# No zero matmuls behind the first products, two quads of tile 1 turned after the last table, and the last tile's copies shared anew

## The chip, the cores and the metric

The kernel runs on one NeuronCore of a Trainium2 chip. The metric is the time of one execution on the device, in microseconds (us): the median of three runs. The kernel of before took 114.93 us (114.39 to 115.38).

## What is computed

A recommendation tower for 512 samples. Each sample has a dense vector `r_bottom_output` (128 numbers) and 26 ids, each of which picks a row of 128 numbers from its own table. The 27 vectors are multiplied with one another, and the 351 products of different vectors go with the dense vector through three layers:

```python
e = stack([tbl_f[ids[:, f]] for f in range(26)], axis=1)     # 512 x 26 x 128
all_emb = concatenate([bottom[:, None, :], e], axis=1)       # 512 x 27 x 128
z = einsum('bfd,bgd->bfg', all_emb, all_emb)[:, triu(k=1)]   # 512 x 351
h = concatenate([z, bottom], axis=1)                         # 512 x 479
h = relu(h @ W_top1 + b_top1)                                # 512 x 512
h = relu(h @ W_top2 + b_top2)                                # 512 x 256
y = h @ W_top3                                               # 512 x 1
```

## The kernel before, in words

The 512 samples are four tiles of 128. The dimension of 128 has to lie on the partitions for the products, in `embT` (128 partitions, sample, slot), and the 26 tables get there in two ways.

**Ten tables of 1000 rows by one-hot products** (o0 to o9 in the written order). The whole table is loaded (`raw`). ScalarE makes its upper half of the digits (`hi`, L632), VectorE the rest (`lo`, L550). TensorE spreads the table's 512 ids over the partitions (`spread_ids`, L447), ScalarE copies them from PSUM in two versions (`less`, L621 and L622), VectorE compares them with row numbers and gives the one-hot matrix (`pick`, L545, four pieces of a table), and TensorE multiplies: 16 matmuls of 512 columns (L369, L371), two `pick` halves and two digit halves to each piece. The result, 128 x 512 in one PSUM bank, is copied to `embT` (L519): for tables always by ScalarE. `spread_ids(k)` waits until `less(k-2)` is done, as two PSUM banks take turns.

**Sixteen tables by gathers.** GpSimd issues 64 indirect DMAs in a fixed order (L324), 16 for each tile, four to a *quad*. `q13` is quad 3 of tile 1; TensorE turns it (four transposes, L357) once its four gathers have landed, and ScalarE or VectorE (those named in `QUADS_BY_DVE`) copies it to `embT`.

**A tile's products** (g0 to g3, `gram`, L388): 64 small matmuls in fp32, of which the trace has 128 records, into four PSUM banks. They wait for every table, for the tile's own quads and for the copies of the products of the tile before. 40 small copies (L528, `move_pair`) then bring the 351 products to `pairs`: VectorE takes samples' quarter 1 and 0, ScalarE quarters 2 and 3, and in tiles 0 to 2 ScalarE also takes the last piece of quarter 1, so 19 to 21. In tile 3 it is 20 to 20, and ScalarE does the four ReLUs of tile 2's first layer (L638) after ten of its copies.

**The layers**: a00 to a23 are the four parts of the first layer of tiles 0 to 2 (L395, L399), b0 to b2 the second (L425), c0 to c2 the third (L432); zt, zh, z1 and z2 are the last tile's, and the third layer of it (L500) comes last.

All engines walk one written list, `ORDER` (L111 to L115); each does its own part of every step, in that order. f0, between q21 and g1, is 16 matmuls of zeros (`fill`, L439). The turned blocks use the PSUM banks in turn (`BANK`, L138): up to `FIRST_FILL`, the number of steps up to the last table, all six banks, after it banks 0 and 1, since the products take the other four. A turn waits until the block that lay in its bank before is copied (`BEFORE`, L139).

Of the kernel before, what the change touches and what calls it, by code (L numbers as in the profile page):

```python
# [25 lines left out]
TILES = B // P  # L26
LAST = TILES - 1
# [9 lines left out]
ONEHOT = 10  # L37
# [2 lines left out]
SPLITS = 3  # L40
AHEAD = 2
WARM = (4, 8)
FILL = 16
ONEHOT_TABLES = [f for f in range(NTAB) if VOCAB[f] == TROWS][:ONEHOT]
GATHER_TABLES = [f for f in range(NTAB) if f not in ONEHOT_TABLES]

# [44 lines left out]
PLACED = []  # L91
# [8 lines left out]
def pair_place(a, b):  # L100
# [8 lines left out]


ORDER = """  # L111
    o0 o1 q00 o2 q01 o3 q02 o4 r0 q03 o5 q10 o6 q11 o7 q12 o8 q13 o9
    q20 g0 q21 f0 g1 q22 q23 a00 a01 a02 a03 g2 q30 q31 b0 a10 a11 a12 a13 q32 c0 b1
    a20 q33 a21 c1 g3 a22 a23 zt b2 zh z1 z2 c2
"""  # L115


# [19 lines left out]
FIRST_FILL = max(n for n, (step, t, i) in enumerate(TURNS) if step == "onehot" or t == 0) + 1  # L137
BANK = [(n + TURN_BANKS) % (TURN_BANKS + GRAM_BANKS) if n < FIRST_FILL else n % TURN_BANKS for n in range(len(TURNS))]  # L138
BEFORE = [max((m for m in range(n) if BANK[m] == BANK[n]), default=None) for n in range(len(TURNS))]  # L139
QUADS_BY_DVE = ("q20", "q22", "q30", "q32", "q33")  # L140
BY_DVE = [step == "quad" and f"q{t}{i}" in QUADS_BY_DVE for step, t, i in TURNS]


DVE_SAMPLES, ACT_SAMPLES = (0, 1), (2, 3)
DVE_OF_1 = [len(PLACED) - (t < LAST) for t in range(TILES)]


def moved(samples, tiles):

    handed = min(tiles, LAST)  # L150
    return tiles * len(samples) * len(PLACED) + (handed if samples == ACT_SAMPLES else -handed)


def turn(step, t, i):
# [8 lines left out]
def build(nc, bottom, ids, ids_onehot, tables, w1_pairs, w1_bottom, b1, w2, b2, w3, out):  # L163
    ctx = ExitStack()
    with ctx:
# [6 lines left out]
        def sem(name):  # L172
            return ctx.enter_context(nc.semaphore(name))
# [34 lines left out]
        h2_ps = ps("h2_ps", [P, 4, P])  # L208
# [34 lines left out]
        s_pairD = sem("s_pairD")  # L243
        s_pairA = sem("s_pairA")
# [95 lines left out]
        def _(pe):  # L340
# [36 lines left out]
            def gram(t):  # L377
                wait_turns(pe, max(last_turn(t), FIRST_FILL - 1))
                pe.wait_ge(s_pad, t + 1)
                if t:  # L380
                    pe.wait_ge(s_pairD, moved(DVE_SAMPLES, t))
                    pe.wait_ge(s_pairA, moved(ACT_SAMPLES, t))
                for m in range(PRODUCTS):
                    b0 = t * P + m * PACK
                    at = m % IN_BANK * PAIR * NF
                    for left in (0, PAIR):
                        two = embT[:, b0 + left:b0 + left + PAIR, :]
                        last = nc.tensor.matmul(  # L388
                            gram_ps[left * SLOT:left * SLOT + PAIR_ROWS, m // IN_BANK, at:at + PAIR * NF],
                            two.rearrange("p b s -> p (b s)")[:, 0:PAIR_ROWS], two[:, :, 0:NF], start=True, stop=True)  # L390
                last.then_inc(s_gram, 1)
# [11 lines left out]
            def layer1(t, n):  # L403
                if n == 0:
                    if t == 0:
                        pe.wait_ge(s_w1, 16 * (PAIR_CHUNKS + 2))
                    pe.wait_ge(s_pairD, moved(DVE_SAMPLES, t + 1))
                    pe.wait_ge(s_pairA, moved(ACT_SAMPLES, t + 1))
                    if t:
                        pe.wait_ge(s_h1, N1 * t)  # L410
                layer1_bottom(h1_ps[:, n, :], t, n)
                last = layer1_pairs(h1_ps[:, n, :], t, n)
                if n == N1 - 1:
                    last.then_inc(s_h1mm, 1)
# [22 lines left out]
            def fill(bank, times):  # L437
                for _ in range(times):
                    nc.tensor.matmul(bank.rearrange("p n b -> p (n b)"), zeros[:, 0:P], zeros[:], start=True, stop=True)  # L439
# [4 lines left out]
            def spread_ids(k):  # L444
                if k >= 2:
                    pe.wait_ge(s_less, k - 1)
                nc.tensor.matmul(idb_ps[k % 2], sel[:, k, :], idval[:], start=True, stop=True).then_inc(s_idmm, 1)  # L447
# [7 lines left out]
            for step, t, i in STEPS:  # L455
                if step == "bottom":
                    turn_bottom(turn(step, t, i))
                if step == "onehot":
                    if i % 2 == 0 and i + AHEAD < ONEHOT:
                        spread_ids(i + AHEAD)  # L460
                        spread_ids(i + AHEAD + 1)
                    onehot(turn(step, t, i), i)
                if step == "quad":
                    turn_quad(turn(step, t, i), t, i)
                if step == "gram":
                    gram(t)
                if step == "fill":
                    fill(h2_ps[:, :, :], FILL)
                if step == "layer1":
                    layer1(t, i)  # L470
                if step == "layer2":
                    layer2(t)
                if step == "layer3":
                    layer3(t)
                if step == "last_turned_bottom":
                    wait_turns(pe, len(TURNS) - 1)
                    for n in range(TURN_BANKS):
                        layer1_bottom(last1[n], t, n)
                if step == "last_h1_bottom":
                    pe.wait_ge(s_h1, N1 * t)  # L480
                    layer1_bottom(last1[2], t, 2)
                if step == "last_layer1":

                    pe.wait_ge(s_pairD, moved(DVE_SAMPLES, TILES))
                    pe.wait_ge(s_pairA, moved(ACT_SAMPLES, TILES))
                    layer1_bottom(last1[3], t, 3)
                    for n in range(N1):
                        layer1_pairs(last1[n], t, n).then_inc(s_last1mm, 1)
                if step == "last_layer2":
                    for k in range(N1):  # L490
                        pe.wait_ge(s_last1A if k % 2 else s_last1D, k // 2 + 1)
                        for n in range(N2):
                            last = nc.tensor.matmul(last2[n], w2s[:, k, n * P:(n + 1) * P], h1[:, t % 2, k, :],  # L493
                                                    start=(k == 0), stop=(k == N1 - 1))
                            if k == N1 - 1:
                                last.then_inc(s_last2mm, 1)
                if step == "last_layer3":
                    for k in range(N2):
                        pe.wait_ge(s_last2A if k % 2 else s_last2D, 1)
                        last = nc.tensor.matmul(last3, w3s[:, k:k + 1], h2[:, t % 2, k, :],  # L500
                                                start=(k == 0), stop=(k == N2 - 1))
                    last.then_inc(s_ymm, 1)
# [32 lines left out]
        def _(dve):  # L535
# [33 lines left out]
            for step, t, i in STEPS:  # L569
# [6 lines left out]
                if step in ("bottom", "onehot", "quad"):  # L576
                    n = turn(step, t, i)
# [3 lines left out]
                if step == "gram":  # L581
                    if t == 0:
                        for later in range(1, TILES):
                            pad(later)
                        dve.wait_ge(s_clear, PAIR_CHUNKS)
                    dve.wait_ge(s_gram, t + 1)
                    before = moved(DVE_SAMPLES, t)
                    for s, first in ((1, before), (0, before + DVE_OF_1[t])):
                        for n in range(DVE_OF_1[t] if s else len(PLACED)):
                            if PLACED[n][3] is not None:  # L590
                                dve.wait_ge(s_pairD, first + PLACED[n][3] + 1)
                            move_pair(nc.vector.tensor_copy, t, n, s, s_pairD)
                if step == "layer3" and t < LAST - 1:
                    dve.wait_ge(s_ymm, t + 1)
                    nc.vector.tensor_copy(y_place(t), h2_ps[0:1, N2, :].rearrange("o (s m) -> o s m", s=PACK)).then_inc(s_y, 1)
# [14 lines left out]
        def _(act):  # L610
# [36 lines left out]
            for step, t, i in STEPS:  # L647
# [3 lines left out]
                if step in ("bottom", "onehot", "quad"):  # L651
                    n = turn(step, t, i)
# [3 lines left out]
                if step == "gram":  # L656
                    if t == 0:
                        act.wait_ge(s_clear, PAIR_CHUNKS)
                    act.wait_ge(s_gram, t + 1)
                    before = moved(ACT_SAMPLES, t)  # L660
                    for n in range(len(PLACED)):
                        if t == LAST and n == len(PLACED) // 2:
                            relu1(t - 1)
                        for k, s in enumerate(ACT_SAMPLES):
                            if PLACED[n][3] is not None:
                                act.wait_ge(s_pairA, before + PLACED[n][3] * len(ACT_SAMPLES) + k + 1)
                            move_pair(nc.scalar.copy, t, n, s, s_pairA)
                    for n in range(DVE_OF_1[t], len(PLACED)):
                        act.wait_ge(s_pairD, moved(DVE_SAMPLES, t) + DVE_OF_1[t])
                        move_pair(nc.scalar.copy, t, n, 1, s_pairA)  # L670
                if step == "layer1" and i == N1 - 1 and t < LAST - 1:
                    relu1(t)
                if step == "layer2":
# [58 lines left out]
```

## Time and profile before

| | |
|---|---|
| median of three runs | 114.93 us (114.39 to 115.38) |
| the profiled execution's own time | 114.85 us |
| its span, first to last instruction | 113.0 us |
| TensorE busy | 101.4 us, 90% of the span |
| VectorE, ScalarE, GpSimd busy | 72.2, 67.9, 66.2 us |
| granted TensorE clock | 1.00 over the span |

The span is 1.85 us shorter than the execution's time. Start times below are counted from the span's start. The ends of matmuls are modelled and overlap the next one, so the pace of TensorE is read from start to start. A time of a step is known from its place in the written order.

### The profile page before, as it was taken

How to read it: one execution, taken by the hardware profiler on the slowest of the kernel's cores; microseconds unless marked ns; L12 is line 12 of the kernel's file. 1: busy time of each engine (PE TensorE's matmuls, PEld its weight loads, DVE VectorE, ACT ScalarE, POOL GpSimd, SP SyncE). 2: the span in 40 equal slices, each digit the busy share in tenths (PEclk: the TensorE clock that was granted, in tenths of full speed). 3: DMA queues.
4: the chain of work that ended last, by engine and by line, in shares of the span. 5: the costliest groups of instructions: out<-in, count | busy, mean ns of one | idle time of the engine just before them, and what ended most of it. 6: DMA issues, size and time to landing. Idle time of an engine off the chain costs nothing.

```text
span 113.0 us, 2560 instructions
## 1 busy us (share of the span) xinstructions
PE 101.4 (90%) x1018; PEld 82.4 (73%) x1018; DVE 72.2 (64%) x150; ACT 67.9 (60%) x161; POOL 66.2 (59%) x71
## 2 busy tenths in 40 slices
PE   5999999999999999978879588959999799957992
PEld 1327877886887887855865288949999699957991
DVE  5995997997978799960568604870785221485121
ACT  5556789598599878261229904992799120499212
POOL 2777777777778777777677767777777000000000
PEclk9999999999999999999999999999999999999999
DMA  1699999999372343545119221211121000000000
GB/s 34 194 247 236 245 244 239 223 223 229 94 215 80 109 109 92 129 112 190 52 46 242 60 52 52 70 46 52 52 70 46 23 0 6 0 0 0 6 0 1
DMA packets 5993, 11.65 MB, mean 103 GB/s; under 512 B 2042, under 2 KB 3054, under 8 KB 5982
## 3 DMA queue, kind: packets, MB, share of 16 engines
q1 hardware_dynamic: 3914, 7.28, 24.6%
q0 software_dynamic: 2048, 4.20, 15.0%
q8 instruction: 8, 0.13, 0.5%
q10 hardware_dynamic: 20, 0.02, 0.1%
q14 instruction: 3, 0.02, 0.1%
HBM read 11.49 MB, written 0.00 MB: 102 GB/s over the span
## 4 chain that ended last, share of the span: by engine, by line
POOL 34%; PE 31%; issue 12%; DVE 11%; ACT 6%; DMA 4%; DVEq 0%
POOL emb L324 34%; PE work_ps L388 13%; DVE pairs L528 10%; PE h_ps L399 6%; ACT pairs L528 5%; PE h_ps L425 3%; PE work_ps L399 2%; PE work_ps L357 2%; DMA emb<-in_tbl,idx 2%; DMA idx<-in_ids 2%; PE work_ps L493 2%; DVE embT L519 1%; PE h_ps L395 1%; ACT h L638 1%; PE h_ps L432 1%
## 5 line engine op out<-in xcount | busy, mean ns | idle before, releaser
L324 POOL DMA_INDIRECT emb<-in_tbl,idx x64 | 65.4, 1021 | 20.7 <-issue 19.2
L528 ACT COPY pairs<-work_ps 27x128 f32<-27x128 f32 (+7 forms) x83 | 21.2, 256 | 19.3 <-PE work_ps L388 17.4
L369 PE MATMUL work_ps<-pick,hi 125*128 125x512 f32 x80 | 32.1, 401 | 0.0
L545 DVE TENSOR_SCALAR pick<-idb,rowid 125x1024 fp32r<-125x1024 f32 x40 | 28.9, 762 | 4.7 <-PE work_ps L371 4.7
L528 DVE COPY pairs<-work_ps 27x128 f32<-27x128 f32 (+7 forms) x77 | 21.5, 279 | 15.3 <-PE work_ps L388 13.0
L371 PE MATMUL work_ps<-pick,lo 125*128 125x512 f32 x80 | 31.2, 390 | 0.0
L519 ACT COPY embT<-work_ps 128x512 f32<-128x512 f32 x22 | 19.1, 941 | 10.7 <-PE work_ps L371 10.4
L369 PEld LDWEIGHTS work_ps<-pick,hi 125*128 125x128 f32 x80 | 15.0, 188 | 4.2 <-issue 1.3
L388 PE MATMUL work_ps<-embT 128*59 128x54 f32 x512 | 14.9, 218 | 3.4 <-DVE pairs L528 1.4
L388 PEld LDWEIGHTS work_ps<-embT 128*59 128x59 f32 x512 | 14.3, 134 | 4.5 <-issue 3.1
L371 PEld LDWEIGHTS work_ps<-pick,lo 125*128 125x128 f32 x80 | 15.1, 188 | 2.9
L399 PE MATMUL h_ps<-pairs,w1p 128*128 128x128 f32 x104 | 13.7, 275 | 0.0
L632 ACT CAST hi<-raw 125x1024 fp32r<-125x1024 f32 (+1 forms) x11 | 10.8, 985 | 3.4 <-DMA raw<-in_tbl 3.3
L399 PEld LDWEIGHTS h_ps<-pairs,w1p 128*128 128x128 f32 x104 | 12.7, 192 | 0.0
L550 DVE TENSOR_TENSOR lo<-raw,hi 125x1024 fp32r<-125x1024 f32 (+1 forms) x11 | 12.3, 1118 | 0.0
L357 PE MATMUL work_ps<-ident,emb 128*128 128x128 f32 x64 | 9.5, 276 | 2.2 <-DMA emb<-in_tbl,idx 2.2
L357 PEld LDWEIGHTS work_ps<-ident,emb 128*128 128x128 f32 x64 | 7.3, 141 | 4.2 <-issue 3.4
L519 DVE COPY embT<-work_ps 128x512 f32<-128x512 f32 x5 | 3.6, 714 | 9.9 <-PE work_ps L357 9.8
L425 PE MATMUL h_ps<-h,w2s 128*128 128x128 f32 x48 | 6.0, 279 | 1.8 <-ACT h L638 1.1
L425 PEld LDWEIGHTS h_ps<-h,w2s 128*128 128x128 f32 x48 | 5.6, 192 | 2.2 <-ACT h L638 2.2
L621 ACT COPY idb<-h_ps 125x512 f32<-125x512 f32 x10 | 6.0, 599 | 1.0 <-PE h_ps L447 1.0
L439 PE MATMUL work_ps<-zeros 128*128 128x512 bf16 x12 | 5.5, 628 | 1.2 <-DVE zeros L556 1.2
(45 smaller groups left out, 62.1 us busy)
## 6 DMA issues: line engine op xcount, KB each, us to landing
raw<-in_tbl SPq DMA_DIRECT2D x9, 448.0 KB
emb<-in_tbl,idx POOLq DMA_INDIRECT x64, 3.5
w1p<-in_w_pairs SPq DMA_DIRECT2D x4, 256.0 KB, 3.5
w2s<-in_w SPq DMA_DIRECT2D x1, 512.0 KB
raw<-in_tbl SPq DMA_DIRECT2D x9, 52.0 KB
raw<-in_tbl SPq DMA_DIRECT2D x2, 224.0 KB
bot<-in_bottom SPq DMA_DIRECT2D x1, 256.0 KB, 8.6
w1b<-in_w_bottom SPq DMA_DIRECT2D x1, 256.0 KB, 3.6
```

Of the source, the lines that this page charges most:

```text
L324: pool.indirect_dma_start(emb[:, t % 2, slot - FIRST_GATHERED, :], None, tables[f], bass.IndirectOffsetOnAxis(ap=idx[:, t, f:f + 1], axis= ...
L357: last = nc.tensor.transpose(work_ps[:, BANK[n], k, :], emb[:, t % 2, slot - FIRST_GATHERED, :], ident[:])
L369: nc.tensor.matmul(acc, hi[:, k % SPLITS, chunk, :], pick[:, c, half, :], start=(c + half == 0), stop=False)
L371: last = nc.tensor.matmul(acc, lo[:, k % SPLITS, chunk, :], pick[:, c, half, :], start=False, stop=(chunk == CHUNKS - 1))
L388: last = nc.tensor.matmul(gram_ps[left * SLOT:left * SLOT + PAIR_ROWS, m // IN_BANK, at:at + PAIR * NF], two.rearrange("p b s -> p (b s)") ...
L399: last = nc.tensor.matmul(acc, w1p[:, c, n * P:(n + 1) * P], pairs[:, c, t * P:(t + 1) * P], start=False, stop=(c == PAIR_CHUNKS - 1))
L425: last = nc.tensor.matmul(h2_ps[:, n, :], w2s[:, k, n * P:(n + 1) * P], h1[:, t % 2, k, :], start=(k == 0), stop=(k == N1 - 1))
L519: copy(dst, src).then_inc(done, 1)
L528: copy(dst.rearrange("p g (k m) -> p g k m", k=BANKS), src.rearrange("p k m g -> p g k m")).then_inc(done, 1)
L545: nc.vector.tensor_scalar(pick[:, c], idb[:, k % IDBS], rowid[:, c:c + 1], None, ALU.is_equal).then_inc(s_pick, 1)
L550: nc.vector.tensor_tensor(split_chunks(lo[:, k % SPLITS], k, step), split_chunks(raw[:, k % RAWS], k, step), split_chunks(hi[:, k % SPLITS ...
L632: nc.scalar.copy(split_chunks(hi[:, k % SPLITS], k, step), split_chunks(raw[:, k % RAWS], k, step)).then_inc(s_hi, 1)
```

## The change

Four things change. (1) The written order: q12 and q13 go behind o9, q20 behind g0; f0 is gone, with its zeros; b0 goes ahead of q31, q23 behind a02, and c1 ahead of q33. As `FIRST_FILL` is now 17 and not 19, q12 is turned in bank 1 and q13 in bank 0, in which o9 lies, so q13 waits for the copy of o9. (2) q12 is copied by VectorE. (3) The spreads of ids, which came in pairs ahead of o0, o2, o4 and o6, come now as spread 2 ahead of o0, pairs ahead of o1, o3 and o5, and spread 9 ahead of o7. (4) In the last tile VectorE takes 21 copies and ScalarE 19; ScalarE goes through quarter 2 and then quarter 3, where it took them by turns, and does the four ReLUs after 12 copies and not after 10.

```diff
-FILL = 16
+FILLS = ()
@@
 ORDER = """
-    o0 o1 q00 o2 q01 o3 q02 o4 r0 q03 o5 q10 o6 q11 o7 q12 o8 q13 o9
-    q20 g0 q21 f0 g1 q22 q23 a00 a01 a02 a03 g2 q30 q31 b0 a10 a11 a12 a13 q32 c0 b1
-    a20 q33 a21 c1 g3 a22 a23 zt b2 zh z1 z2 c2
+    o0 o1 q00 o2 q01 o3 q02 o4 r0 q03 o5 q10 o6 q11 o7 o8 o9
+    q12 q13 g0 q20 q21 g1 q22 a00 a01 a02 q23 a03 g2 q30 b0 q31 a10 a11 a12 a13 q32 c0 b1
+    a20 c1 q33 a21 g3 a22 a23 zt b2 zh z1 z2 c2
 """
@@
-QUADS_BY_DVE = ("q20", "q22", "q30", "q32", "q33")
+QUADS_BY_DVE = ("q12", "q20", "q22", "q30", "q32", "q33")
@@
+def share_pieces(t):
+    last = len(PLACED) - 1
+    dve = [(s, n) for s in (1, 0) for n in range(len(PLACED))]
+    if t < LAST:
+        dve.remove((1, last))
+        return dve, [(s, n) for n in range(len(PLACED)) for s in (2, 3)] + [(1, last)]
+    act = [(s, n) for s in (2, 3) for n in range(len(PLACED))]
+    act.remove((2, last))
+    return dve + [(2, last)], act
+
+BY_ENGINE = [share_pieces(t) for t in range(TILES)]
+DVE, SCALAR = 0, 1
+RELU_AFTER = 12
@@ TensorE, a step "onehot"
-                    if i % 2 == 0 and i + AHEAD < ONEHOT:
-                        spread_ids(i + AHEAD)
-                        spread_ids(i + AHEAD + 1)
+                    if i == 0:
+                        spread_ids(AHEAD)
+                    if i % 2:
+                        for k in range(i + AHEAD, min(i + AHEAD + 2, ONEHOT)):
+                            spread_ids(k)
                     onehot(turn(step, t, i), i)
@@ VectorE, a step "gram"
-                    for s, first in ((1, before), (0, before + DVE_OF_1[t])):
-                        for n in range(DVE_OF_1[t] if s else len(PLACED)):
-                            if PLACED[n][3] is not None:
-                                dve.wait_ge(s_pairD, first + PLACED[n][3] + 1)
-                            move_pair(nc.vector.tensor_copy, t, n, s, s_pairD)
+                    for k, (s, n) in enumerate(BY_ENGINE[t][DVE]):
+                        if s not in (0, 1):
+                            dve.wait_ge(s_pairA, moved_of(SCALAR, t, s))
+                        elif PLACED[n][3] is not None:
+                            dve.wait_ge(s_pairD, moved(DVE, t) + BY_ENGINE[t][DVE].index((s, PLACED[n][3])) + 1)
+                        move_pair(nc.vector.tensor_copy, t, n, s, s_pairD)
@@ ScalarE, a step "gram"
-                    for n in range(len(PLACED)):
-                        if t == LAST and n == len(PLACED) // 2:
+                    for k, (s, n) in enumerate(BY_ENGINE[t][SCALAR]):
+                        if t == LAST and k == RELU_AFTER:
                             relu1(t - 1)
...
```

## Rows read from the trace of the kernel before

**Rows 1.** The page, chain that ended last, share of the span by engine
```profile
POOL 34%; PE 31%; issue 12%; DVE 11%; ACT 6%; DMA 4%; DVEq 0%
```
**Rows 2.** Windows: us, busy us (x instructions) of PE, PEld, DVE, ACT, POOL, granted clock, DMA
```profile
9.09:53.10 44.01, 43.42 (x203) 34.34 (x202) 35.94 (x46) 32.28 (x44) 34.26 (x33) 1.00 0.69 173
```
**Rows 3.** Timeline of GpSimd: start us, us, what; last gathers of q20 and q33
```profile
51.49 0.95 POOL L324 DMA_INDIRECT emb<-in_tbl,idx  x1 [0.30 <-issue]
...
86.51 0.95 POOL L324 DMA_INDIRECT emb<-in_tbl,idx  x1 [0.30 <-issue]
```
**Rows 4.** Timeline of TensorE from o9's turn to g1: start us, us, what [idle before]
```profile
48.99 0.63 PE L357 MATMUL work_ps<-ident,emb 128*128 128x128 f32 x4 [0.59 <-DMA emb<-in_tbl,idx]
...
54.11 0.63 PE L357 MATMUL work_ps<-ident,emb 128*128 128x128 f32 x4 [0.86 <-DMA emb<-in_tbl,idx]
54.67 3.68 PE L388 MATMUL work_ps<-embT 128*59 128x54 f32 x128
59.13 0.63 PE L357 MATMUL work_ps<-ident,emb 128*128 128x128 f32 x4 [0.79 <-DMA emb<-in_tbl,idx]
59.60 3.62 PE L439 MATMUL h_ps<-zeros 128*128 128x512 bf16 x16
64.59 2.81 PE L388 MATMUL work_ps<-embT 128*59 128x54 f32 x96 [1.38 <-DVE pairs L528]
68.16 1.08 PE L388 MATMUL work_ps<-embT 128*59 128x54 f32 x32 [0.76 <-issue]
```
**Rows 5.** Timeline of TensorE up to o0
```profile
4.15 3.59 PE L439 MATMUL work_ps<-zeros 128*128 128x512 bf16 x8
7.68 0.57 PE L447 MATMUL h_ps<-idval,sel 10*125 10x512 f32 x1
8.67 0.49 PE L447 MATMUL h_ps<-idval,sel 10*125 10x512 f32 x1 [0.43 <-ACT idb L622]
9.09 0.50 PE L369 MATMUL work_ps<-pick,hi 125*128 125x512 f32 x1
```
**Rows 6.** Timeline of ScalarE: ids of tables 1 and 2 copied
```profile
8.02 0.60 ACT L622 ACTIVATE idb<-h_ps 125x512 f32<-125x512 f32 x1
...
11.14 0.61 ACT L622 ACTIVATE idb<-h_ps 125x512 f32<-125x512 f32 x1
```
**Rows 7.** Timeline of TensorE: q00, spreads 4 and 5, o2, q01, o3
```profile
16.48 0.60 PE L357 MATMUL work_ps<-ident,emb 128*128 128x128 f32 x4
17.01 0.72 PE L447 MATMUL h_ps<-idval,sel 10*125 10x512 f32 x2
17.67 0.51 PE L369 MATMUL work_ps<-pick,hi 125*128 125x512 f32 x1
...
21.43 0.60 PE L357 MATMUL work_ps<-ident,emb 128*128 128x128 f32 x4
21.78 0.48 PE L369 MATMUL work_ps<-pick,hi 125*128 125x512 f32 x1
```
**Rows 8.** Timeline of VectorE: last three one-hot pieces of o9
```profile
47.59 2.19 DVE L545 TENSOR_SCALAR pick<-idb,rowid 125x1024 fp32r<-125x1024 f32 x3
```
**Rows 9.** Timeline of ScalarE: the copy of o9
```profile
53.29 1.02 ACT L519 COPY embT<-work_ps 128x512 f32<-128x512 f32 x1 [2.93 <-PE work_ps L371]
```
**Rows 10.** Timelines of VectorE, ScalarE, TensorE: last tile's copies, b2, z1
```profile
97.39 6.19 DVE L528 COPY pairs<-work_ps 27x128 f32<-27x128 f32 x20 [3.25 <-PE work_ps L388]
...
101.33 2.80 ACT L528 COPY pairs<-work_ps 20x128 f32<-20x128 f32 x10
...
101.36 2.05 PE L425 MATMUL h_ps<-h,w2s 128*128 128x128 f32 x16 [1.15 <-ACT h L638]
...
104.28 0.46 PE L395 MATMUL work_ps<-botT,w1b 128*128 128x128 f32 x2 [0.64 <-ACT pairs L528]
```
**Rows 11.** Windows, columns as in Rows 2: behind TensorE's last matmul
```profile
111.06:113.00 1.94, 0.00 (x1) 0.00 (x0) 0.36 (x1) 0.00 (x0) 0.00 (x0) 1.00 0.00 1
113.00:115.00 2.00, 0.00 (x0) 0.00 (x0) 0.00 (x0) 0.00 (x0) 0.00 (x0) 0.67 0.00 0
```

More of the change, by code:

```diff
@@ L139, with moved, moved_of @@
 BEFORE = [max((m for m in range(n) if BANK[m] == BANK[n]), default=None) for n in range(len(TURNS))]
-QUADS_BY_DVE = ("q20", "q22", "q30", "q32", "q33")
+QUADS_BY_DVE = ("q12", "q20", "q22", "q30", "q32", "q33")
 BY_DVE = [step == "quad" and f"q{t}{i}" in QUADS_BY_DVE for step, t, i in TURNS]
[L144 to L151, printed above, removed]
+def share_pieces(t):
[10 more added lines that the diff above has]
+RELU_AFTER = 12
+def moved(engine, tiles):
+    return sum(len(BY_ENGINE[t][engine]) for t in range(tiles))
+def moved_of(engine, t, s):
+    return moved(engine, t) + max(k for k, piece in enumerate(BY_ENGINE[t][engine]) if piece[0] == s) + 1
 def turn(step, t, i):
@@ L380, in gram @@
                 if t:
-                    pe.wait_ge(s_pairD, moved(DVE_SAMPLES, t))
-                    pe.wait_ge(s_pairA, moved(ACT_SAMPLES, t))
+                    pe.wait_ge(s_pairD, moved(DVE, t))
+                    pe.wait_ge(s_pairA, moved(SCALAR, t))
                 for m in range(PRODUCTS):
@@ L406, in layer1 @@
                         pe.wait_ge(s_w1, 16 * (PAIR_CHUNKS + 2))
-                    pe.wait_ge(s_pairD, moved(DVE_SAMPLES, t + 1))
-                    pe.wait_ge(s_pairA, moved(ACT_SAMPLES, t + 1))
+                    pe.wait_ge(s_pairD, moved(DVE, t + 1))
+                    pe.wait_ge(s_pairA, moved(SCALAR, t + 1))
                     if t:
@@ L467, in _ @@
                 if step == "fill":
-                    fill(h2_ps[:, :, :], FILL)
+                    fill(h2_ps[:, :, :], FILLS[i])
                 if step == "layer1":
@@ L482, in _ @@
                 if step == "last_layer1":
-                    pe.wait_ge(s_pairD, moved(DVE_SAMPLES, TILES))
-                    pe.wait_ge(s_pairA, moved(ACT_SAMPLES, TILES))
+                    pe.wait_ge(s_pairD, moved(DVE, TILES))
+                    pe.wait_ge(s_pairA, moved(SCALAR, TILES))
                     layer1_bottom(last1[3], t, 3)
@@ L586, in _ @@
                     dve.wait_ge(s_gram, t + 1)
-                    before = moved(DVE_SAMPLES, t)
-                    for s, first in ((1, before), (0, before + DVE_OF_1[t])):
-                        for n in range(DVE_OF_1[t] if s else len(PLACED)):
-                            if PLACED[n][3] is not None:
-                                dve.wait_ge(s_pairD, first + PLACED[n][3] + 1)
-                            move_pair(nc.vector.tensor_copy, t, n, s, s_pairD)
+                    for k, (s, n) in enumerate(BY_ENGINE[t][DVE]):
[4 more added lines that the diff above has]
+                        move_pair(nc.vector.tensor_copy, t, n, s, s_pairD)
                 if step == "layer3" and t < LAST - 1:
@@ L659, in _ @@
                     act.wait_ge(s_gram, t + 1)
-                    before = moved(ACT_SAMPLES, t)
-                    for n in range(len(PLACED)):
-                        if t == LAST and n == len(PLACED) // 2:
+                    for k, (s, n) in enumerate(BY_ENGINE[t][SCALAR]):
+                        if t == LAST and k == RELU_AFTER:
                             relu1(t - 1)
[L664 to L670, printed above, removed]
+                        if s not in (2, 3):
+                            act.wait_ge(s_pairD, moved_of(DVE, t, s))
+                        elif PLACED[n][3] is not None:
+                            act.wait_ge(s_pairA, moved(SCALAR, t) + BY_ENGINE[t][SCALAR].index((s, PLACED[n][3])) + 1)
+                        move_pair(nc.scalar.copy, t, n, s, s_pairA)
                 if step == "layer1" and i == N1 - 1 and t < LAST - 1:
```

## The prediction

> **What bounds the kernel now.** I read the page first. Its chain of waits names GpSimd for a third of the span [rows 1], but that is a chain that ends at one gather, so the next view is what TensorE does around it. The windows show that from the start of o0 to the end of o9 TensorE is busy for 43.42 of 44.01 us [rows 2]: these 44 us are TensorE's, and a step taken out of them moves all that follows. Then the timeline of TensorE from there on [rows 4]. q13 waits for its gather and starts at 48.99; o9 ends at 53.10 (its last matmul starts at 52.87, and the pace is 0.23); q20 waits for its gather (issued at 51.49 [rows 3], 2.5 us on its way), starts at 54.11, and g0 only then, at 54.67. From g0 to g1 TensorE waits for copies: g0's end at 58.35, 19 copies of VectorE at 0.31 each (6.19 for 20 in the last tile [rows 10]), g1 at 64.59. The 16 zeros, 59.60 to 63.22, lie wholly in that wait. After that the kernel runs as g1, 5.9 us of copies, g2, 14.07 us in which TensorE is nearly full, g3, copies, and the last tile's layers from 104.28 to the end.
>
> **The one-hot stretch.** Spread 3 waits for ScalarE's copy of table 1's ids, which ends at 8.62 [rows 6]: TensorE sits 0.43 us, starts it at 8.67, and o0 at 9.09 [rows 5]. In the new order only spread 2 stands ahead of o0. It starts at 7.68 and takes 0.42 as the other does, so o0 starts at 8.10, 0.99 earlier. Its operands are there: `pick` and `lo` of its first quarter are done by 7.04. Spreads 3 and 4 come behind o0, at 11.9. Spread 4 waits for table 2's ids, copied by 11.75 [rows 6], so just not late; this is the narrowest place. Spreads cost the same wherever a pair stands: q00 and a pair take 16.48 to 17.67, that is 1.19, a quad alone 0.35 [rows 7], so a pair is 0.84 and one alone about 0.50. The old loop had three pairs behind o0, the new one has three and a single: 0.50 lost. q12 leaves: 0.39 and 0.10 by which a table behind a quad is longer than one behind a table, 0.49. q13 leaves: 1.13 (48.24, o8's end, to 49.37) and 0.10, so 1.23, of which 0.75 was the wait for its gather [rows 4]. The first pair has no quad ahead of it, 0.06 gained. Sum 0.99 - 0.50 + 0.49 + 1.23 + 0.06 = 2.27: o9 ends at 50.8.
>
> Does another engine hold it? VectorE needs 4.03 us for a table (four pieces at 0.73 [rows 8] and 1.13 for `lo`), TensorE 3.63 for o8 and o9, which now have no quad between them. Counted on from o7 (start 39.7), `lo` of o9 is ready at 46.8 and o9 starts at 47.1; its last piece is ready at 49.0 and needed at 49.9. q11 is wanted at 38.9 and its last gather was issued at 35.55: the way of q20's took 2.5, which would do. These covers are 0.3 to 0.9 us thick; if they are gone, the stretch gives back what is missing. Bounds of the gain in this stretch: 1.2 (only the two quads and no start) and 2.4.
>
> **The start of g0.** ScalarE's copy of o9 begins 0.42 behind the start of its last matmul and takes 0.92 until the next thing can go [rows 9]. With the last matmul at 50.57 it is done at 51.9. q12 is turned in bank 1 meanwhile (its gather landed by 44.1) and copied by VectorE, with the three pads of 1.94 us behind it, done by 53.2 and not needed before g1. q13 sits in o9's bank: it starts at 52.0, 0.56 us, and g0 at 52.6. q13 in front of g0 costs 0.56 there, less than q20 did with its wait. Gain 54.67 - 52.60 = 2.07.
>
> **From g0 to g1.** g0 ends at 56.3, the 19 copies run from 56.4 to 62.3, g1 starts at 62.5, again 2.07 earlier. q20 follows g0 (landed at 53.98), q21 has its gather at 59.05 as before, as GpSimd's queue is not moved. Both are copied behind the products' copies and not waited for by g1. Zeros taken away: nothing in the sum, as they lay in the wait. What is left uncovered is the clock, see below. In g1 there is a stall of 0.76 us with no releaser at 67.40 [rows 4]; a change of the instruction stream could move or remove it. Bounds 0 and 0.76, taken as it is, since only g1 has it and g1 stays.
>
> **Behind g1.** g2 comes 5.87 us of copies and one quad's copy behind g1, and q22, a00 to a03 and q23 (5.4 us) still fit; q23 has gone back by three parts since its gather lands at 69.1 and g1's end is now 67.2. b0 ahead of q31 and c1 ahead of q33 change no amount of work between g2 and g3. q30 to q33 land by 74, 79, 84 and 89 (last issue 86.51, with the 2.5 on the way [rows 3]) and are wanted at 77.6, 80, 85 and 90.2: all there, the last by a microsecond. Nothing added, nothing gained: g3 at 91.7.
>
> **The last tile.** VectorE's copies end 6.19 behind their start, ScalarE's with the ReLUs 6.75. Now 21 at 0.31 are 6.50 and 19 at 0.28 with 1.14 are 6.46. z1 started 6.89 behind the copies' start [rows 10]; now 6.50 and 0.14 to TensorE: 6.64 to 6.67, since b2 would end at about the same time (its ReLUs are two copies, 0.56 us, later; it takes 1.9). Gain 0.22, bounds -0.3 (ScalarE's copies of one quarter at VectorE's pace of 0.31 and b2 in the way) and 0.3.
>
> **Sum.** 2.07 + 0.22 = 2.29 against the profiled execution's 114.85: 112.56. That execution stands 0.08 below the median of the three runs, so 112.6.
>
> **What the zeros may have held: the clock.** Two paces are in the trace. The first zeros go at 3.59 / 8 = 0.45 us or, start to start, 0.43 [rows 5], the half level of 1.2 GHz; those of f0 at 3.62 / 16 = 0.23 [rows 4], the full 2.4 GHz. TensorE's longest wait between is 1.4 us and the clock holds. Behind the last matmul, at 111.06, it still holds at 113.00, and the mean of the 2 us after that is 0.67 [rows 11], so it fell to half at about 113.7, after 2.6 us of nothing. The new kernel has two waits of this size in a row, 56.9 to 59.05 and 59.7 to 62.5, 2.2 and 2.8 us, with 0.6 us of transposes between them. No row shows whether such a pair brings the clock down.
> The Trainium skill (TensorE: Matmul & The Clock Gate, "HAM oscillation — how this bites in real kernels") tells of a kernel whose short bursts of matmuls between longer waits started each burst at half clock. By that rule g1 would start at half clock, and the rival below would be the forecast.
>
> **Rivals.**
> 1. *The clock falls in the copy wait and comes back inside g1.* For it: the fall after 2.6 us of nothing [rows 11]. Against: each wait has an end before or about there, with transposes between. Price: g1 is 3.65 us of work; half of it at half clock adds 1.8. Time 112.6 + 1.8 = 114.4, from 113.4 to 115.1. The layers' parts behind g1 are covered by its copies.
> 2. *The clock is down for the whole of g1*: slower than before. At the start the zeros ran at half pace without a break from 4.15 to 7.7 [rows 5], so the return can take as long as g1. Price 3.65, and 112.6 + 3.65 = 116.2. It decides from the point at which the added time passes 2.3 us, that is with over 60% of g1 at half clock.
> 3. *The early stretch doesn't come forward*: spread 4, `lo` or q11's gather is late, and only the quads' part stays (1.2 and 0.2). Time 113.4.
> 4. *The stall in g1 goes* with the zeros: 112.6 - 0.76 = 111.8. I count this within the forecast's range.
>
> **Chances.** Forecast (111.5 to 113.1) 0.46; rival 1 0.32; rival 2 0.11; rival 3 0.11. About 1%, 1.15 us, is what a measurement of this kernel can tell from no change. Faster than 113.8: nearly all of the forecast, a fifth of rival 1, most of rival 3: 0.59. Slower than 116.1: half of rival 2 and a little of rival 1: 0.08. Within: 0.33. The range, 111.4 to 115.5, takes in the forecast with the stall gone and rival 1; rival 2 is left out above.
>
> **What would show it.** o0 at 8.1 and o9's end at 50.8; q13 0.1 behind o9's copy; g0 at 52.6 and g1 at 62.5; g1's 128 records in 3.7 us plus at most one stall (at 5 us or more with a granted clock below 1.00 in that stretch, rival 1 or 2 holds); g3 at 91.7 with no wait for a gather ahead of q33; z1 6.65 behind the start of the last copies. The prediction is wrong if g1's start and end move by different amounts, or if TensorE shows waits in front of o1, o8 or o9.

## The result: 116.75 us in the first four executions, where 112.6 was forecast

The changed kernel took 116.75 us (four executions, 116.69 to 116.92) against 115.03 for the kernel before, a ratio of 1.016 (95% interval 1.011 to 1.021). The range had ended at 115.5. The profiled execution took 116.72 us, its span is 114.9 us. Medians and ranges below are of all executions; the ratios and their intervals leave out the ones far above the fastest of the same kernel, which for the changed kernel are mostly the ones with the longest half clock.

Two lines of the changed kernel's page differ from before: the granted clock in 40 slices is not full everywhere, and the chain of waits no longer follows GpSimd's gathers [rows 1] but TensorE.

```profile
PEclk9999999999999999999999657999999999999999
...
PE 80%; DVE 11%; ACT 5%; issue 2%; DVEq 0%
```

Next the timeline of TensorE of the changed kernel (start us, us, engine, line, what, count, idle time before and its releaser), at the start and from o9's last matmul to g1. Lines have moved: L464 is the spread, L386 and L388 the tables, L374 the quads, L405 the products, L456 the zeros and L547 the copies.

```profile
7.68 0.79 PE L464 MATMUL h_ps<-idval,sel 10*125 10x512 f32 x1
8.39 0.80 PE L386 MATMUL work_ps<-pick,hi 125*128 125x512 f32 x1
8.99 0.63 PE L388 MATMUL work_ps<-pick,lo 125*128 125x512 f32 x1
9.41 0.63 PE L386 MATMUL work_ps<-pick,hi 125*128 125x512 f32 x1
...
12.40 0.51 PE L388 MATMUL work_ps<-pick,lo 125*128 125x512 f32 x1
12.74 0.39 PE L386 MATMUL work_ps<-pick,hi 125*128 125x512 f32 x1
...
14.88 0.50 PE L386 MATMUL work_ps<-pick,hi 125*128 125x512 f32 x1
...
53.04 0.39 PE L388 MATMUL work_ps<-pick,lo 125*128 125x512 f32 x1
53.28 0.60 PE L374 MATMUL work_ps<-ident,emb 128*128 128x128 f32 x4
54.54 0.66 PE L374 MATMUL work_ps<-ident,emb 128*128 128x128 f32 x4 [0.66 <-ACT embT L538]
55.13 3.68 PE L405 MATMUL work_ps<-embT 128*59 128x54 f32 x128
58.74 1.09 PE L374 MATMUL work_ps<-ident,emb 128*128 128x128 f32 x8
65.04 6.23 PE L405 MATMUL work_ps<-embT 128*59 128x54 f32 x128 [5.21 <-DVE pairs L547]
```

What is to be seen: o0 starts at 8.39, but its matmuls come 0.43 us apart, the half pace, until about 12.6, where they fall to 0.23. The granted clock of the views reads 1.00 there all the same (the leftmost slices of the line above), so here and below the start is read from the pace, and a mean granted clock below 1.00 tells of a fall later on. And g1 takes 6.23 us where it took 4.65 with its stall before [rows 4], behind a wait of 5.21 us in one piece: q20 and q21 are turned back to back right behind g0 (one row of eight records). The windows of the same kernel give the clock of that stretch (us, busy us of PE, PEld, DVE, ACT, POOL, then the granted clock):

```profile
55.13:58.90 3.77, 3.77 (x130) 3.71 (x130) 1.34 (x3) 0.74 (x1) 2.85 (x4) 1.00 0.20 57
59.65:63.83 4.18, 0.18 (x2) 0.00 (x0) 3.78 (x14) 3.81 (x16) 3.26 (x4) 1.00 0.67 189
63.83:65.04 1.21, 0.00 (x0) 0.03 (x1) 1.08 (x5) 1.11 (x5) 0.91 (x2) 0.50 0.17 54
65.04:70.66 5.62, 5.62 (x113) 5.62 (x114) 0.49 (x1) 0.46 (x1) 4.10 (x6) 0.50 0.18 53
70.66:75.00 4.34, 4.34 (x55) 4.28 (x53) 3.34 (x12) 3.37 (x14) 3.43 (x4) 1.00 0.21 60
```

The clock is at its half level from 63.83, when TensorE had had nothing for 4 us, until 70.66, which is nearly all of g1.

Laid side by side, the two profiled executions differ by 1.88 us, as follows (each row from start to start).

| stretch | before | after | difference |
|---|---|---|---|
| to the start of o1 | 12.85 | 14.88 | +2.03 |
| o1 to o9's last matmul | 40.02 | 38.16 | -1.86 |
| from there to g0 | 1.80 | 2.09 | +0.29 |
| g0 to g1 | 9.92 | 9.91 | -0.01 |
| g1 to g2 | 11.39 | 12.96 | +1.57 |
| g2 to g3 | 17.68 | 17.83 | +0.15 |
| g3 to z1 | 10.62 | 10.40 | -0.22 |
| z1 to the end | 8.76 | 8.69 | -0.07 |

So the work that was taken out did go (1.86 and 0.22), and two places at half clock took more than that back. The 1.57 at g1 is the half clock less the stall of g1, which is gone. Whether the change makes both of them, or one comes with any kernel, the runs below had to tell. Theory G is that the zeros of f0 had held the clock over the wait ahead of g1. For the start there are two: theory S, that the new place of the spreads keeps the clock down, and rival L, that it differs between executions whatever the kernel is.

### The profile page after: what moved, and what is told of

Its sections match the earlier page's. It is cut to its first block, busy times and chain, and to the rows that moved or that the text cites. A ratio compares the mean times of both kernels' runs of the same rounds, so it can differ in the third digit from the quotient of the medians.

```text
span 114.9 us, 2528 instructions
## 1 busy us (share of the span) xinstructions
PE 102.3 (89%) x1002; PEld 85.1 (74%) x1002; DVE 73.8 (64%) x152; ACT 67.2 (58%) x159; POOL 65.2 (57%) x71
## 4 chain that ended last, share of the span: by engine, by line
PE 80%; DVE 11%; ACT 5%; issue 2%; DVEq 0%
PE work_ps L386 18%; PE work_ps L388 17%; PE work_ps L405 15%; DVE pairs L547 9%; PE h_ps L416 5%; PE h_ps L442 5%; PE work_ps L456 5%; PE work_ps L374 5%; PE h_ps L464 4%; ACT pairs L547 3%; PE work_ps L416 2%; PE work_ps L512 2%; PE h_ps L412 1%; DVE embT L538 1%; ACT h L657 1%
## 5 line engine op out<-in xcount | busy, mean ns | idle before, releaser
L341 POOL DMA_INDIRECT emb<-in_tbl,idx x64 | 64.3, 1005 | 20.7 <-issue 19.2
L547 DVE COPY pairs<-work_ps 27x128 f32<-27x128 f32 (+7 forms) x78 | 21.8, 279 | 18.2 <-PE work_ps L405 12.1
L386 PE MATMUL work_ps<-pick,hi 125*128 125x512 f32 x80 | 33.3, 416 | 0.0
L564 DVE TENSOR_SCALAR pick<-idb,rowid 125x1024 fp32r<-125x1024 f32 x40 | 29.4, 772 | 5.7 <-PE work_ps L388 5.5
L547 ACT COPY pairs<-work_ps 27x128 f32<-27x128 f32 (+7 forms) x82 | 21.0, 256 | 19.8 <-PE work_ps L405 15.1
L388 PE MATMUL work_ps<-pick,lo 125*128 125x512 f32 x80 | 32.3, 404 | 0.0
L538 ACT COPY embT<-work_ps 128x512 f32<-128x512 f32 x21 | 18.5, 942 | 13.3 <-PE work_ps L388 12.6
L405 PE MATMUL work_ps<-embT 128*59 128x54 f32 x512 | 17.3, 237 | 6.4 <-DVE pairs L547 5.2
L405 PEld LDWEIGHTS work_ps<-embT 128*59 128x59 f32 x512 | 16.8, 153 | 7.1 <-issue 5.6
L386 PEld LDWEIGHTS work_ps<-pick,hi 125*128 125x128 f32 x80 | 15.8, 198 | 5.0 <-issue 1.0
L388 PEld LDWEIGHTS work_ps<-pick,lo 125*128 125x128 f32 x80 | 15.8, 197 | 3.1
L374 PE MATMUL work_ps<-ident,emb 128*128 128x128 f32 x64 | 9.7, 277 | 0.7 <-ACT embT L538 0.7
L374 PEld LDWEIGHTS work_ps<-ident,emb 128*128 128x128 f32 x64 | 7.4, 141 | 2.1 <-ACT embT L538 0.9
L538 DVE COPY embT<-work_ps 128x512 f32<-128x512 f32 x6 | 4.3, 709 | 4.0 <-PE work_ps L374 3.9
L456 PE MATMUL work_ps<-zeros 128*128 128x512 bf16 x12 | 5.5, 630 | 1.2 <-DVE zeros L575 1.2
```

The lines of the kernel that those rows point to most:

```text
L341: pool.indirect_dma_start(emb[:, t % 2, slot - FIRST_GATHERED, :], None, tables[f], bass.IndirectOffsetOnAxis(ap=idx[:, t, f:f + 1], axis= ...
L374: last = nc.tensor.transpose(work_ps[:, BANK[n], k, :], emb[:, t % 2, slot - FIRST_GATHERED, :], ident[:])
L386: nc.tensor.matmul(acc, hi[:, k % SPLITS, chunk, :], pick[:, c, half, :], start=(c + half == 0), stop=False)
L388: last = nc.tensor.matmul(acc, lo[:, k % SPLITS, chunk, :], pick[:, c, half, :], start=False, stop=(chunk == CHUNKS - 1))
L405: last = nc.tensor.matmul(gram_ps[left * SLOT:left * SLOT + PAIR_ROWS, m // IN_BANK, at:at + PAIR * NF], two.rearrange("p b s -> p (b s)") ...
L538: copy(dst, src).then_inc(done, 1)
```

## The first four runs: each place by itself

**The changed kernel with the zeros back.**

```diff
-FILLS = ()
+FILLS = (16,)
-    q12 q13 g0 q20 q21 g1 ...
+    q12 q13 g0 q20 q21 f0 g1 ...
```

> The changed kernel with f0's 16 zeros back between q21 and g1. Theory G (the clock falls because TensorE has nothing for 5.2 us ahead of g1): the granted clock stays 1.00 from g0 to g2, g1 takes 4.4 us with its stall of 0.76 or 3.65 without, and the time goes from 116.75 to 115.0 (114.3 if the stall stays away). Rival R (the fall comes from something else in the new order, the zeros do not keep the clock): g1 stays at 6.2 us and the time at 116.7.

Measured: 113.5 us (112.8 to 114.2), 0.984 of before (0.977 to 0.991), so below both kernels, and 1.5 below what theory G had expected (the later runs say why: 116.75 was not the changed kernel's usual time). Its profiled execution is the best pair to the changed kernel's, since its start was just as late (o1 at 14.79 against 14.88, g1 at 65.05 against 65.04). TensorE's timeline of this run:

```profile
58.65 1.09 PE L374 MATMUL work_ps<-ident,emb 128*128 128x128 f32 x8
59.58 3.62 PE L456 MATMUL h_ps<-zeros 128*128 128x512 bf16 x16
65.05 3.68 PE L405 MATMUL work_ps<-embT 128*59 128x54 f32 x128 [1.85 <-DVE pairs L547]
```

Its windows:

```profile
63.30:65.05 1.75, 0.00 (x1) 0.04 (x1) 1.59 (x6) 1.63 (x6) 1.45 (x2) 1.00 0.30 75
65.05:68.73 3.68, 3.68 (x129) 3.62 (x130) 0.40 (x1) 0.37 (x1) 2.77 (x4) 1.00 0.20 57
```

g1 is 3.68 us at a clock of 1.00 and 6.23 without the zeros: 2.55 us, and the spans of the two executions differ by 2.54. That the zeros keep the clock is shown, and R is out. The 3.6 us of matmuls on zeros cost nothing and save 2.5.

**The kernel before without its zeros.**

```diff
-    q20 g0 q21 f0 g1 ...
+    q20 g0 q21 g1 ...
```

> The kernel of before without f0, nothing else. Theory G: g1 at half clock, 6.2 us, without the stall, so 1.8 us more: 116.8. Rival R: the zeros were not what kept the clock, the time stays at 115.0. If the clock comes back early within g1, 115.9.

Measured: 117.4 us (115.6 to 117.9), where before had 115.0. The ratio of 1.012 (0.999 to 1.025) does not show by itself that it is slower; the clock does: every one of the four executions had a mean granted clock of 0.97. In the profiled one it fell at 63.7, was at half when g1 began at 67.04 and came back at 70.50, and g1 took 5.25 us:

```profile
67.04:70.50 3.46, 3.46 (x70) 3.46 (x72) 0.00 (x0) 0.36 (x1) 2.55 (x4) 0.50 0.20 53
70.50:72.30 1.80, 1.80 (x65) 1.74 (x63) 0.00 (x0) 0.00 (x0) 1.25 (x2) 1.00 0.19 52
```

So losing the clock needs nothing of the new order, only the zeros gone. The size (about 2.4 between the medians) has the start in it: here o1 began at 16.3, although this kernel's start is that of before, word for word, with its o1 at 12.85.

**Before with the new spreads alone.**

```diff
-                    if i % 2 == 0 and i + AHEAD < ONEHOT:
-                        spread_ids(i + AHEAD)
-                        spread_ids(i + AHEAD + 1)
+                    if i == 0:
+                        spread_ids(AHEAD)
+                    if i % 2:
+                        for k in range(i + AHEAD, min(i + AHEAD + 2, ONEHOT)):
+                            spread_ids(k)
```

> The kernel of before with the spreads of ids ahead of odd tables alone. Theory S (the new start of the tables, with one spread and no wait ahead of o0, is itself why TensorE stays at half clock until 12.6 us, which costs o0 2 us): o0 starts at 8.4 and takes 5.8 us, full clock from 12.6, and the time is 115.4 to 115.8. Rival L (when the clock rises at the start differs from execution to execution, whatever the kernel): a rise anywhere from 7.5 to 12.7 and a time of 114.5 to 115.6, and the kernels of this call have different rises with the same start.

Measured: 114.6 us over ten executions (114.07 to 115.07), 0.997 of before (0.993 to 1.000). The profiled execution had the full clock from 6.9 us and o0 at 7.76, with the very start that had the half clock until 12.6 in the changed kernel. Theory S is out. By the prediction's steps the new spreads gain 0.55 (0.99 - 0.50 + 0.06). The medians differ by 0.4, but this trace gained only 0.24: o9's last matmul starts at 52.63 where it was 52.87. Its o0 was 1.33 earlier and its o1 only 0.23 (12.62 against 12.85), as the two spreads between them took 0.99 us where 0.84 was reckoned, and from o1 to o9's last matmul nothing was gained (40.01 against 40.02), where 0.34 was reckoned; 0.15 of that went to a longer wait for q13's gather (0.74 against 0.59).

**Before with the new written order, f0 kept.**

```diff
-    ... o7 q12 o8 q13 o9 q20 g0 q21 f0 g1 q22 q23 a00 ...
+    ... o7 o8 o9 q12 q13 g0 q20 q21 f0 g1 q22 a00 a01 a02 q23 a03 ...
-QUADS_BY_DVE = ("q20", ...)
+QUADS_BY_DVE = ("q12", "q20", ...)
```

> The kernel of before with the new written order and q12 copied by VectorE, but f0 kept, the old spreads and the old last tile. By the prediction's own steps for the quads (q12 and q13 out of the tables' stretch, q20 behind g0) o9 ends near 51.4, g0 starts near 53.3 and the time is 113.6. If what the stretch gives is lost again at the copy of o9 that q13 and g0 wait for, g0 is at 54.5 and the time 114.8. Theory S says the clock rises at 7.9 here as in the kernel of before; rival L says anywhere from 7.5 to 12.7.

Measured: 114.3 us (112.7 to 114.8), where 113.6 was expected; the ratio of 0.986 (0.974 to 0.998) comes from few executions. This one too had a late clock at the start (o1 at 14.80) and yet g0 at 55.11: from o1 to g0 it needs 40.3 us where before needed 41.8, the 1.5 that the prediction's steps for the quads come to. Its g1 has no stall (3.68 us). Counted from o1 the order gives what it should; counted from zero the start hides it.

## The next four: chance, and how much filling

**Both kernels once more.** Unedited, on another chip than the first four.

> The changed kernel once more, unedited, for where its clock rises at the start. Rival L (chance of the execution): the clock rises at another time than 12.6 us, anywhere from 7.5 to 16, and o0 takes 3.8 to 7 us by it; g1 still runs mostly at half clock, so the time stays from 115.5 to 117.5. Theory S (the new start does it): the rise is at 12.6 again within 0.5.

> The kernel of before once more, unedited. Rival L: the rise is not at 7.9 but anywhere from 7 to 16, and o1 starts at 12.85 plus half of the half-clocked time of o0. Theory S: at 7.9 again. In both g1 has its stall of about 0.76 us and a fetch of instructions inside it.

Measured, one execution each: the changed kernel took 113.23 us, the kernel before 115.50. It is the same program as the one with 116.75, 3.5 us faster, and far below the 115.5 to 117.5 that rival L had expected. TensorE's timeline of the changed kernel in this execution:

```profile
7.68 0.49 PE L464 MATMUL h_ps<-idval,sel 10*125 10x512 f32 x1
8.10 0.50 PE L386 MATMUL work_ps<-pick,hi 125*128 125x512 f32 x1
8.43 0.40 PE L388 MATMUL work_ps<-pick,lo 125*128 125x512 f32 x1
...
50.80 0.39 PE L388 MATMUL work_ps<-pick,lo 125*128 125x512 f32 x1
51.03 0.60 PE L374 MATMUL work_ps<-ident,emb 128*128 128x128 f32 x4
52.30 0.66 PE L374 MATMUL work_ps<-ident,emb 128*128 128x128 f32 x4 [0.66 <-ACT embT L538]
52.89 3.68 PE L405 MATMUL work_ps<-embT 128*59 128x54 f32 x128
56.49 1.24 PE L374 MATMUL work_ps<-ident,emb 128*128 128x128 f32 x8
62.81 4.99 PE L405 MATMUL work_ps<-embT 128*59 128x54 f32 x128 [5.07 <-DVE pairs L547]
```

Its windows from q21 on:

```profile
59.20:62.30 3.10, 0.00 (x0) 0.00 (x0) 2.79 (x11) 2.83 (x12) 2.19 (x4) 1.00 0.44 129
62.30:65.72 3.42, 2.91 (x59) 2.94 (x60) 0.96 (x2) 0.92 (x2) 2.57 (x3) 0.50 0.20 58
65.72:69.00 3.28, 3.28 (x86) 3.22 (x84) 1.07 (x4) 1.06 (x5) 2.61 (x3) 1.00 0.23 62
```

With the clock full from 7.7 us on, o0 starts at 8.10, o9's last matmul at 50.80, g0 at 52.89 and g1 at 62.81: the prediction had 8.10, 50.57, 52.60 and 62.5. The clock still falls in the wait, but it is back inside g1, which takes 4.99. And in the kernel before the clock fell in this execution in spite of f0: TensorE had 2.20 us of nothing behind the zeros, g1 began at 64.67 and the clock fell 0.37 us later, at 65.04. g1 took 5.24 us there:

```profile
62.60:65.04 2.44, 0.36 (x13) 0.40 (x15) 1.66 (x6) 2.27 (x8) 1.83 (x3) 1.00 0.22 59
65.04:68.46 3.42, 3.42 (x77) 3.42 (x74) 0.00 (x0) 0.10 (x1) 2.50 (x4) 0.50 0.13 40
```

Rival L holds for the start: one and the same kernel has it early and late. Over all profiled executions the clock rose at 12.4 us or later in four of the eight with the new start and in two of the four with the old one. The expected stall with a fetch inside g1 came in neither execution.

**Half the zeros.**

```diff
-FILLS = (16,)
+FILLS = (8,)
```

> The changed kernel with 8 zeros between q21 and g1 where 16 are known to keep the clock. TensorE then has nothing from about 61.5 to 65.0, 3.6 us. Theory G in its plain form (the clock falls on the length of the wait alone, as at the end of the kernel after 2.6 us): it falls, g1 takes 5 to 6.2 us in most executions and the time is 115 to 116. Rival: 8 are enough, g1 at 3.7 us, the time at 113.5 as with 16.

Measured: 113.4 us (112.6 to 113.7), 0.988 of before (0.982 to 0.995): as good as 16, and not the 115 to 116 of theory G in its plain form, that the length of the wait alone decides. Three of the four executions had a mean granted clock of 1.00. Whether they had the wait of 3.6 us behind the zeros is not shown: the profiled one had none, as q21 came late. In it the clock was down from 59.46 to 62.88, and fell ahead of the zeros, which start at 60.21; what came before was a thin stretch, with q20 and then 1.76 us of waiting for q21's gather:

```profile
57.20:59.46 2.26, 0.50 (x5) 0.32 (x4) 2.01 (x9) 2.06 (x9) 1.86 (x2) 1.00 0.71 165
59.46:62.88 3.42, 3.20 (x11) 1.32 (x9) 3.07 (x12) 3.13 (x13) 2.50 (x4) 0.50 0.48 139
62.88:66.00 3.12, 3.12 (x106) 2.86 (x104) 0.68 (x1) 0.62 (x1) 2.24 (x3) 1.00 0.20 50
```

The zeros ran at half pace there and the clock was back before g1. So zeros can help in two ways: they keep the clock, and where it is lost they take the half clock on themselves. The run also shows that transposes in a wait are no sure cover: the longest unbroken wait was 1.76 us, shorter than the 1.85 over which the clock had held behind 16 zeros.

**The start without a spread ahead of o0** (on the kernel with 16 zeros).

```diff
-                    if i == 0: spread_ids(AHEAD)
-                    if i % 2: (pairs)
+                    for k in {1: (2, 3), 2: (4,), 3: (5, 6), 5: (7, 8), 7: (9,)}.get(i, ()):
+                        spread_ids(k)
```

> The changed kernel with the 16 zeros back and no spread ahead of o0: the start's zeros run into o0, spreads 2 and 3 come ahead of o1, 4 alone ahead of o2, the rest as in the changed kernel. If the breaks around the ten-row spread at 7.7 us (0.7 us for one matmul) keep the clock at half for so long, it now rises by 11 us at the latest, o0 starts at 7.7, o1 by 13.2, and the time is 112.3 to 112.9, with less scatter than the 112.8 to 114.2 with the spread ahead. If the breaks do not matter, the rise is anywhere up to 16 as before and the one spread more in the stretch costs 0.4: 113.9.

Measured: 113.6 us over nine executions (112.9 to 114.6). The profiled execution had the clock from 7.9. The time does not differ from the 113.5 with the spread ahead, and lies nearer the 113.9 expected if the breaks do not matter; nothing firm on them follows.

## The last four, on one chip side by side

> The changed kernel, unedited, in five rounds beside the others of this call. Theory W (what the clock does depends on how the execution happens to stand to it, both at the start and in the wait ahead of g1, and the change has taken away the zeros that mostly keep it): granted clock below 1.00 in every execution, times spread from 113.2 to 117, median 115. Rival C (the first result was one chip's): the times stay at 113.2, a granted clock of 0.985 each time.

> The changed kernel with 16 zeros between q21 and g1, again, on the chip of the run above. Theory W: the clock stays 1.00 in most executions, times 112.0 to 114.2, median 113.3, and 1 to 2.5 us below the changed kernel on the same chip. Rival C: no more than 0.5 us below it.

> The changed kernel with 8 zeros behind q20, ahead of the wait for q21's gather, and 12 behind q21. In the run with 8 zeros behind q21 alone the clock fell at 59.5, in the thin stretch before q21, and in the second run of the kernel of before at 65.0, behind the zeros. If every wait of more than about 1.5 us has to be filled, the clock now stays 1.00 in all executions, g1 takes 3.7 or 4.7 us and the median is 112.9, at or below that with 16 zeros in one place. If the two places give nothing over one, it is the same 113.3. If 12 zeros end too late for g1 it is 0.3 worse.

> The changed kernel with 16 zeros between q21 and g1, and 12 instead of 8 zeros at the start ahead of spread 2, so that TensorE has full matmuls without a break from 4.2 to 9.3 us. If an unbroken stretch brings the clock up sooner, it is at full before o0 starts in nearly all executions, o0 takes 3.8 us from 8.5 to 9.5, and the time is 112.6 to 113.3 with less scatter. If the rise is as late as before (12 to 16 us), the later start of o0 is a loss of 1: 114.2.

The edits of the last two, on the changed kernel and on the one with 16 zeros:

```diff
-    g0 q20 q21 g1              # e12
+    g0 q20 f0 q21 f1 g1        # FILLS = (8, 12)
-WARM = (4, 8)                  # e9
+WARM = (4, 12)
```

| kernel | executions | median of all | lowest to highest | mean granted clock below 1.00 |
|---|---|---|---|---|
| before | 23 | 115.04 | 114.03 to 117.73 | 5 |
| changed, unedited | 13 | 115.29 | 113.43 to 116.90 | 13 |
| changed with 16 zeros | 6 | 113.62 | 112.54 to 114.34 | 1 |
| changed with 8 and 12 zeros | 6 | 113.70 | 112.89 to 114.32 | 0 |
| changed with 16 zeros, 12 at the start | 9 | 113.91 | 112.64 to 115.58 | 1 |

The ratio to before is 0.992 (0.988 to 0.996) for the changed kernel. With 16 zeros it is 0.986 (0.981 to 0.992), with two fills 0.988 (0.984 to 0.993), with the longer start 0.993 (0.989 to 0.997).

Theory W is borne out: over its 18 executions the changed kernel never once had a full clock, its times lie between 113.2 and 116.9, and the first four were from the upper end: 4 of these 13 were at 116.3 or more. Were executions drawn one by one from such a spread, four in a row up there would come about once in a hundred times ((4/13)^4). So the first four probably had something in common, and what that was, no run shows. Against before the changed kernel is here neither clearly faster nor slower; the 1.6% of the first comparison is no more its constant loss than the 0.8% here is its gain. With the zeros back it is faster than before by 1.5 us on the first chip and by 1.4 us here. Two fills are no better than one. The longer start showed no gain either, and its scatter of 3 us is the opposite of what was expected.

One thing came out beside it. The stall of 0.76 in g1 goes with a fetch of instructions. In the traces of DMA (queue: packets, MB, share) the kernel with 16 zeros, in its execution profiled here, fetches between 64 and 66 us:

```profile
q8 instruction: 1, 0.02, 3.7%
```

Its TensorE was in g1 then, and stalled:

```profile
63.53 2.81 PE L405 MATMUL work_ps<-embT 128*59 128x54 f32 x96 [1.59 <-DVE pairs L547]
67.10 1.08 PE L405 MATMUL work_ps<-embT 128*59 128x54 f32 x32 [0.76 <-issue]
```

The same kernel in its earlier execution had that fetch between 58.9 and 60.5, in the wait, and none from 64 to 68.4; its g1, shown above, has no stall. Every profiled execution at full clock fits: fetch started within g1 and a stall in the kernel before [rows 4], the one with new spreads, the one with 8 zeros, the one with the dense start; fetch in the wait and no stall in the four others. In the changed kernel the fetch fell inside g1 (66.7 us) and no stall followed; g1 at half clock uses its instructions up more slowly, which may be why, but this is not shown. The stall costs more than its 0.76: from g1 to g2 it took 11.39 us in the kernel with 16 zeros here, and 10.40 in its earlier execution without a stall. So it is a third thing, beside the clock at the start and at g1, by which equal kernels differ. Why the fetch comes early in one execution and late in another of the same kernel is open.

## Why the prediction was wrong, step by step

The profiled execution took 4.16 us more than the 112.56 of the sum. By the prediction's own terms 2.24 of them arose before o1 and 1.57 between g1 and g2; no other stretch missed by more than 0.23.

**The bound and the tables' stretch: right within 0.2.** TensorE was the bound. The prediction's terms put o1 at 12.64 (o0 at 8.10, its 3.76, and a pair of spreads with no quad ahead of it at 0.78) and so 37.9 us from there to the last matmul of o9; 38.16 were measured (38.17 in the second execution). The missing 0.2 is in the spreads: with the old spreads and the new order the same stretch took 38.22, so behind o1 the new ones gained 0.06 where 0.34 was reckoned (a pair less at 0.84, a single more at 0.50). Neither VectorE nor q11's gather held it in these two. The narrowest place that the prediction named, spread 4 behind the copy of table 2's ids, did give way in the execution with 16 zeros of the last four:

```profile
12.95 0.49 PE L464 MATMUL h_ps<-idval,sel 10*125 10x512 f32 x1 [0.35 <-ACT idb L641]
```

There o1 began 5.13 us behind o0, where the second execution of the changed kernel needed 4.53.

**The start of o0: wrong, and the larger of the two misses.** The step was "so o0 starts at 8.10" with a length of 3.76. It started at 8.39 and took 5.8, as the clock stood at half until 12.6; o1 began at 14.88, 2.24 us late. I had taken the clock of one profiled execution for a property of the kernel. The profiled start of before is just as much a matter of chance: in the four executions with its start o1 began at 12.85, 12.73, 16.3 and 14.8. That 8.10 was met in the second execution, which had the clock from 7.7, is luck of the same kind. No rival had this, and the range had no room for it.

**g0: right.** 2.03 us from o9's last matmul to g0 forecast, 2.09 measured, q13 behind the copy of o9 as written.

**The wait ahead of g1: wrong in its premise.** The step was "q21 has its gather at 59.05 as before, as GpSimd's queue is not moved", and on it rested two waits of 2.2 and 2.8 us with transposes between. GpSimd's queue holds the same instructions, but its times differ between executions: q21's last gather was issued at 55.5 and in the second execution at 54.6, where before it was at 56.5, and in before's second execution at 55.7. In the first execution the late start alone would have done it too, as g0 ended at 58.7, just ahead of 59.05. So q21 followed q20 at once, and one wait of 5.2 us was left (5.07 in the second). The clock fell in both. Nor would the split have been safe: in the profiled execution with 8 zeros q21 did wait for its gather (start 59.17), and the clock fell at 59.46. So the other half of the step, that transposes between two waits stand against a fall, failed as well. Rival 1 described the second execution (g1 of 4.99), rival 2 the first (6.23), and together they had a chance of 0.43 against the forecast's 0.46, though the only row on the matter, the fall within 2.6 us of idling [rows 11], spoke for them. All 18 executions of the changed kernel lost the clock; that the forecast was thought likelier was the error of judgement.
The Trainium skill (TensorE: Matmul & The Clock Gate, "HAM oscillation — how this bites in real kernels") tells of a kernel in which each burst of matmuls behind a long wait for data starts at half clock. These runs agree: g1 began at 0.50 behind waits of 5.21 and 5.07 us in the changed kernel and of 5.75 in the kernel of before without zeros.

**The price of half clock: too high, and partly given back.** 3.65 us, a doubling, was the bound for all of g1. It was 2.55 (6.23 against 3.68 with nearly all of it at 0.50), 1.7 times and not twice. That the stall would stay was wrong as well: it went wherever its fetch did not start inside a g1 at full clock. With it g1 had taken 4.65, so its going gave 0.97 back. Rival 2's 116.2 lay near the result by luck: it reckoned 3.65 more at g1, where 1.58 came, and left out the 2.24 of the start.

**Behind g1: nearly right.** q33's gather was there. But the new order, which moves b0 and c1 there and was put at nothing, costs 0.15: g2 to g3 took 17.83 or 17.84 us in every profiled execution with the new order and 17.68 in every one with the old. (By its own terms the prediction's g3 is at 91.6, not 91.7.)

**The last tile: right.** z1 came 6.67 us behind the start of the last copies, forecast 6.64 to 6.67, the 0.22 gained. It was 6.66 to 6.68 in all nine profiled executions with the new sharing and 6.86 to 6.89 in all five with the old, of which one, the kernel before with the new written order, had the new order as well.

## What to carry to other kernels

Zero matmuls in a wait of TensorE look free to remove because they lie off the chain; ask first what clock the work behind them runs at. Here the clock held over waits of up to 1.85 us behind zeros, fell once with 2.2 us of nothing, and was lost every time a wait of 5 us was left bare. What follows a queue of gathers can move without the queue being touched, so a wait that is split by such an event should be priced unsplit too, and here transposes between two waits did not keep the clock. And where the clock at the start comes at 7 us in one execution and at 13 or 16 in the next, compare kernels from a mark behind it, such as the start of the second table, and time them in many executions.

## What was not expected of the hardware

The time at which the clock rises at the start is between 7.0 and 15.9 us over the profiled executions with the start of before, and between 6.9 and 12.9 over those with the new one; each us of it costs o0 about 0.5. What decides it was not found. At half clock the small fp32 products take 1.7 times as long, while the 512-column matmuls go from 0.23 to 0.43, 1.9 times. The clock fell 2.6 us behind the last zeros in one execution of before, the last 0.37 of them already in g1, and held over 1.9 us of nothing behind them in another run.
